# Two adapted layers on one core: B's spread over the partitions and the prologue rebuilt, x of pairs 0 and 1 split by GpSimd

**Profile.** How to read it: one execution, slowest core, us unless ns; L and a number is a source line. 1 busy time by engine, 2 the same in 40 slices (tenths; PEclk the granted TensorE clock), 3 DMA queues, 4 the chain that set the end, 5 groups by cost and what they waited for, 6 DMA issues and landing times.

```text
span 138.9 us, 1894 instructions
## 1 busy us (share of the span) xinstructions
PE 119.7 (86%) x702; PEld 102.3 (74%) x702; DVE 83.6 (60%) x171; ACT 56.7 (41%) x94; POOL 23.8 (17%) x30
## 2 busy tenths in 40 slices
...
GB/s 148 244 405 280 238 362 413 415 41 216 151 215 239 242 300 416 398 182 216 274 254 52 0 0 0 0 5 0 0 0 0 0 5 0 0 0 0 196 328 81
DMA packets 8360, 21.95 MB, mean 158 GB/s; under 512 B 1152, under 2 KB 1536, under 8 KB 8352
## 3 DMA queue, kind: packets, MB, share of 16 engines
...
## 4 chain that ended last, share of the span: by engine, by line
PE 63%; DMA 20%; POOL 4%; issue 3%; ACT 2%; DVE 2%; SPq 2%; POOLq 0%
PE bank L835 57%; DMA b<-b_rows 7%; DMA w_in<-in_W,rows_i 6%; DMA w_in<-in_W 4%; PE bank L872 2%; POOL w_in L338 2%; DMA b_rows<-c_lo 2%; POOL s_c L354 1%; ACT a L418 1%; SPq L293 1%; POOL x_in L353 1%; PE bank L1088 1%; PE bank L843 1%; DVE c_lo L747 0%; DVE a L678 0%
## 5 line engine op out<-in xcount | busy, mean ns | idle before, releaser
L835 PE MATMUL bank<-c_hi,w_hi 128*128 128x256 f32 x64 | 18.9, 295 | 9.3 <-DMA b<-b_rows 9.3
L338 POOL DMA_INDIRECT w_in<-in_W,rows_i x16 | 17.5, 1094 | 37.3 <-DVE w_lo L535 17.6
L535 DVE TENSOR_TENSOR w_lo<-w_in,w_hi 128x1024 fp32r<-128x1024 f32 x16 | 19.3, 1221 | 6.9 <-ACT w_hi L385 6.8
L835 PEld LDWEIGHTS bank<-c_hi,w_hi 128*128 128x128 f32 x64 | 12.9, 202 | 9.7 <-issue 9.6
L835 PE MATMUL bank<-c_lo,w_hi 128*128 128x256 f32 x64 | 18.7, 293 | 0.0
L835 PE MATMUL bank<-c_hi,w_lo 128*128 128x256 f32 x64 | 18.7, 291 | 0.0
L385 ACT CAST w_hi<-w_in 128x1024 fp32r<-128x1024 f32 x16 | 16.2, 1055 | 5.8 <-DMA w_in<-in_W,rows_i 5.8
L586 DVE SCALAR_TENSOR_TENSOR x_in<-bank,middle_t,x_in 128x256 f32<-128x256 f32 x16 | 7.0, 479 | 17.1 <-PE bank L835 17.1
L835 PE MATMUL bank<-m_hi,x_hi 128*128 128x512 f32 (+1 forms) x36 | 13.9, 386 | 0.0
L835 PE MATMUL bank<-w_hi,x_hi 128*128 128x512 f32 x32 | 13.2, 414 | 0.0
L835 PE MATMUL bank<-m_lo,x_hi 128*128 128x512 f32 (+1 forms) x36 | 13.2, 368 | 0.0
...
## 6 DMA issues: line engine op xcount, KB each, us to landing
w_in<-in_W SPq DMA_DIRECT2D x5, 512.0 KB, 6.7
x_in<-in_x SPq DMA_DIRECT2D x4, 512.0 KB, 9.9
...
b_rows<-c_lo SPq DMA_DIRECT2D x1, 512.0 KB, 2.9
```

What stands on the lines that cost most here:

```text
L338: nc.gpsimd.indirect_dma_start(w_in[:, slot, half * h:half * (h + 1)], None, W0, row).then_inc(w_landed[b][h], 16)
L535: nc.vector.tensor_tensor(part(w_lo[:, b % 2], h), raw(b, h), f32(part(w_hi[:, b % 2], h)), ALU.subtract).then_inc(w_lo_done, 1)
L835: ins = mm(o, st, mv, start=start and n == 0, stop=stop and n == len(parts) - 1)
```

**Timings so far.**

- three runs: 141.28, 141.63, 142.21 us; median 141.63 us
- the profiled execution: 140.82 us, of which the span shown by the trace is 138.9 us
- TensorE busy: 119.7 us (86%)
- VectorE, ScalarE, GpSimd busy: 83.6 (60%), 56.7 (41%), 23.8 us (17%)
- chain that ended last: PE 63%; DMA 20%; POOL 4%; issue 3%; ACT 2%; DVE 2%; SPq 2%
- DMA: 21.95 MB, mean 158 GB/s

**Task.**

```
# layer 0 (weight W0[id] of each sequence, dense L0_ffn, adapter chosen by start indices)
w = weight[adapter_ids];  c = einsum('bsi,boi->bso', x, w)
y = einsum('bsd,od->bso', c, weight) + bias
lo = einsum('bsr,bor->bso', einsum('bsd,brd->bsr', c, A), Bw) * LORA_SCALE
x = x + y + where(use_lora, lo, 0)
# layer 1
base = einsum('bsi,oi->bso', x, weight) + bias
delta = einsum('bsr,bor->bso', einsum('bsi,bri->bsr', x, a_sel), b_sel)
c = base + scale[:, None, None] * delta
# routed part of layer 1: H = c @ W.T + b, z = c @ A, softmax over 8 experts, top 2,
# gate, p_mix = weights @ LiMEs, out = H + (z * p_mix) @ Bmat * scaling
x = x + out
```

**Change tried.**

1. The spread. The store writes G = 4 copies in the order in which they are needed (three of hi, one of lo; a broadcast source), and one DMA over 128 partitions with 8 KB in a row reads them back. For this the ranks of the adapters are laid out by (second of the pair, rank, pair), which changes the index arithmetic, the transposes that turn A (strided output), and which 32 partitions hold lo. The same for be. The split of B moves up on ScalarE and VectorE.
2. The prologue. The A·LiMEs product moves ahead of m_chunk(0), with five warm-up matmuls for eight; its load is the first on SP's queue. w0_rows moves up on VectorE, GpSimd's wait for W23[2] is dropped, x of pair 1 is loaded behind W1. The order of the small products, and of the splits around them, is changed on TensorE, ScalarE and VectorE.
3. x of pairs 0 and 1 is split into lo by GpSimd, between its loads, and no longer by VectorE.

```diff
+            sp.dma_start(late_t[0:R, 0:width(AL)], al).then_inc(al_landed, 16)
             sp.dma_start(w_in[:, 0, D:2 * D], W23[0][:, D:2 * D]).then_inc(w23_landed[0], 16)
...
-            load_x(1)
...
+            load_x(1)
             sp.dma_start(middle_t[:], middle).then_inc(middle_landed, 16)
+            def spread(parts, rows, stored):
+                src = f32(parts[:, 0]).unsqueeze(1).to_broadcast([P, G - 1, parts.shape[-1]])
+                sp.dma_start(rows[0:G - 1].rearrange("g p d -> p g d"), src).then_inc(stored, 16)
+                sp.dma_start(rows[G - 1], f32(parts[:, 1])).then_inc(stored, 16)
+            def gathered(rows):
+                return rows.rearrange("g (k i) d -> (g k) (i d)", i=NP)
...
-            sp.dma_start(b0_rows, f32(b0_parts)).then_inc(b0_stored, 16)
+            spread(b0_parts, b0_rows, b0_stored)
...
-            for g in range(G):
-                at = slice(2 * RANK * g, 2 * RANK * (g + 1))
-                src = b0_rows.rearrange("(i k) t d -> k i t d", k=2 * RANK)[:, :, B_PART[g]]
-                sp.dma_start(f32(b0[at]), src).then_inc(b0_landed, 16)
+            sp.dma_start(f32(flat(b0[:])), gathered(b0_rows)).then_inc(b0_landed, 16)
...
-            pool.wait_ge(w23_landed[2], 16)
+            def x_low(i):
+                pool.wait_ge(x_hi_done, i + 1)
+                nc.gpsimd.tensor_tensor(x_lo[:, i], x_in[:, i], f32(x_hi[:, i]), ALU.subtract).then_inc(x_lo01_done, 1)
             load_w(0)
...
+            x_low(0)
             load_w(1)
+            pool.wait_ge(adapters_done, 2)
...
             load_w(2)
+            x_low(1)
...
-                return nc.scalar.copy(t[:, :, 0:G - 1], pairs(ps).unsqueeze(2)
-                                      .to_broadcast([P, C * NP, G - 1, 2 * RANK]))
+                return nc.scalar.copy(t[:, :, 1:], pairs(ps).unsqueeze(2).to_broadcast([P, C * NP, G - 1, K2]))
...
+            act.wait_ge(g0_landed, 16)
+            nc.scalar.copy(b0_parts[:, 0], rows0[:, D:2 * D]).then_inc(b0_hi_done, 1)
             w_high(1)
...
-                pe.wait_ge(x_lo_done, i + 1)
+                pe.wait_ge(x_lo01_done if i < 2 else x_lo_done, i + 1 if i < 2 else i - 1)
...
-            for _ in range(8):
+            for _ in range(5):
                 mm(bank[5][:], warm[:], warm[:].unsqueeze(1).to_broadcast([P, C, P]), start=True, stop=True)
+            pe.wait_ge(al_landed, 16)
+            for c in range(C):
+                last = mm(bank[4][:, NE * c:NE * (c + 1)], a_t[:, c], l_t, start=True, stop=True)
+            last.then_inc(al_ready, 1)
```

More of the change, by code:

```diff
@@ L38 @@
 G = 4
-B_PART = (0, 0, 1, 0)
+K2 = 2 * RANK
+REST = slice(4 * RANK, 6 * RANK)
 def width(pack):
@@ L551, in low0_low @@
                     at = slice(S * j, S * (j + 1))
[L552 to L553 removed]
+                    last = nc.vector.scalar_tensor_tensor(low0[REST, at], bank[6][REST, at],
+                                                          block[REST, j:j + 1], f32(low0[REST, at]),
                                                           ALU.mult, ALU.subtract)
@@ L613, in adapter_rows @@
-                step(nc.vector.tensor_copy(part_f[:, 3:4], part_i[:, 3:4]))
+                pair, rank, second, stacked = (part_f[:, n:n + 1] for n in (1, 2, 3, 4))
+                step(nc.vector.scalar_tensor_tensor(count[:, 0:1], pair, 2.0, second, ALU.mult, ALU.add))
+                step(nc.vector.tensor_scalar(block[:, 0:1], stacked, 0.0, None, ALU.is_equal))
+                nc.vector.tensor_scalar(block[:, 1:2], stacked, 1.0, None, ALU.is_equal).then_inc(block_done, 1)
+                nc.vector.scalar_tensor_tensor(adapter_i[:, 1:2], ids_f[:, 0:1], float(RANK), rank,
+                                               ALU.mult, ALU.add).then_inc(adapters_done, 1)
@@ L663, in _ @@
             nc.vector.tensor_tensor(ae_f[:], aet[:, :, NS:], ae_f[:], ALU.add).then_inc(ae_summed, 1)
-            dve.wait_ge(be_hi_done, 1)
-            nc.vector.scalar_tensor_tensor(be_parts[:, 1], bank[4][:], s_c[:], f32(be_parts[:, 0]), ALU.mult,
-                                           ALU.subtract).then_inc(be_done, 1)
-            w_low(2)
+            dve.wait_ge(a0_hi_done, 1)
+            nc.vector.tensor_tensor(a0[:, :, 0], pairs(bank[6][:]), f32(a0[:, :, 1]), ALU.subtract).then_inc(a0_done, 1)
             c0_low(0)
+            for h in range(2):
+                dve.wait_ge(w1_hi_done, h + 1)
+                nc.vector.tensor_tensor(part(w1_lo[:], h), raw("w1", h), f32(part(w1_hi[:], h)),
+                                        ALU.subtract).then_inc(w1_lo_done, 1)
+            c0_low(1)
             dve.wait_ge(bes_saved, 1)
@@ L923, in layer_low1, with turn_rows @@
                 low_rank(bank[7][:, 0:2 * S], a1, i, x_hi[:, i], x_lo[:, i]).then_inc(low1_ready, 1)
-            def turn_rows(o, rows):
+            def turn_rows(o, rows, by_pair):
                 for c in range(C):
-                    last = nc.tensor.transpose(chunk(o[:], c), chunk(rows, c), ident[:])
+                    to = chunk(o[:], c)
+                    last = nc.tensor.transpose(to.rearrange("p (i k) -> p k i", k=K2) if by_pair else to, chunk(rows, c),
+                                               ident[:])
                 return last
@@ L979, in _ @@
             pe.wait_ge(g0_landed, 16)
-            turn_rows(bank[6], rows0[:, 0:D]).then_inc(a0_ready, 1)
+            turn_rows(bank[6], rows0[:, 0:D], True).then_inc(a0_ready, 1)
             layer_a(1)
-            pe.wait_ge(b2_lo_done, 1)
-            parts = []
-            for c in range(C):
-                parts += [(b1_hi[:, c], small_parts[:, c]), (b1_lo[:, c], small_parts[:, c, 0:NS])]
-            wide(bank[7], 0, parts)
-            product(bank[7][0:2 * NS, 2 * NS:2 * NS + 2],
-                    [(small_parts[:, c], b2_parts[:, c]) for c in range(C)]).then_inc(smalls_ready, 1)
             turn_c0(0)
-            turn_rows(bank[5], rows1[:, 0:D]).then_inc(a1_ready, 1)
             for i in range(1, NP):
```

141 lines of the change are left out of this document (65 added, 76 removed).

**Effect.** New time over old: 0.972, so faster.

The changed kernel takes 137.98 us (median of 4 runs, 136.58 to 138.21), the kernel before in the same series 141.67 us (141.28 to 142.21): a ratio of 0.972, interval 0.964 to 0.979. The forecast was 133.9 us in a range of 130.0 to 138.5. The sign and most of the mechanism came as forecast; the gain is 3.7 us and not 6.9 to 7.7. The executions of a kernel scatter, some lying over 1.5% above its quickest; medians and ranges here are over all of them, ratios over the quick ones alone. The profiled execution of the changed kernel took 138.1 us, 136.3 of it span.

What follows compares the result with a forecast made beforehand. B's memory round trip held the kernel until layer_b(0, 0), TensorE after 56 us. turn_c0(2) was to move from 55.56 to 48.7, 6.9 us less: span 138.9 - 6.9 = 132.0, plus 1.92 around it, 133.9 us; range 130.0 to 138.5.

Steps and rivals of the forecast that it cites:

- G: The landing of load g0, from which ScalarE's chain was counted: taken at 26.0 us, ends 25.35 and 28.85.
- the dear price: B's spread, store of 1 MB plus read back: 15.4 us, b0 landing at about G + 17, at no cost until G + 19.6.
- the likeliest one: The likeliest case: a gain of 4.5 to 9 us (131.8 to 136.3 us), chance 0.60.
- The hold of VectorE: x_lo(1) on GpSimd delays VectorE's w_low(2) from G + 5.3 to G + 6.85: 1.55 us, other end 0.
- sum of 132.35 without a hold: The kernel time forecast if w_low(2) on VectorE is not delayed by x_lo(1) on GpSimd; 133.9 us with the delay.
- the rival with its two stops: TensorE's clock falls at stops before turn_c0(0) and inside layer_b(0, 0), about 1.5 us each: 136.9 us, chance 0.13.
- The stop of 2.9 us: TensorE's forecast stop inside layer_b(0, 0), after half of its products, waiting for low0_lo: 2.9 us.
- G + 21.1: Forecast end of low0_lo on VectorE, 0.6 us behind low0_hi; layer_b(0, 0) then had 1.6 us left.
- G + 4.35: End of ScalarE's run of b0_hi, w_high(1), ae_rows, save_c0(0) and x_hi(1), all behind its wait for g0.
- The deeper gain: Rival: x(0) not slowed, x_lo 1.5 us, no hold, g0 landing in 5.0 us; 4.8 us less, 129.1 us, chance 0.15.
- A too slow GpSimd: Rival: x_lo on GpSimd beyond 2.5 us counts twice; gain gone at 5.95 us, 142.9 us at 7; chance 0.06.
- The late spread: Rival: b0 lands last before layer_b(0, 0); trip of 20 us gives 135.8 us, 25 us about 140.8; chance 0.06.

Runs made afterwards that it cites:

- x1_on_dve: The changed kernel with x_lo(1) back on VectorE and x_lo(0) still on GpSimd: 135.52 us, ratio 0.970 to the kernel before.
- x_on_dve: The changed kernel with both x_lo(0) and x_lo(1) back on VectorE: 136.07 us, ratio 0.973 to the kernel before.
- best_pool: The changed kernel, x_lo on GpSimd, ready work moved ahead of b0_hi, low0 copies ahead of the fourth W0 split, b0_lo and ae sum moved earlier: 133.35 us.
- x0_on_dve: The changed kernel with x_lo(0) back on VectorE and x_lo(1) still on GpSimd: 137.14 us, ratio 0.971 to the kernel before.
- g0_first: The changed kernel with g0 issued on GpSimd ahead of x_lo(0) and load_w(1): 136.53 us, the kernel before 142.09.
- busy_pe3: The changed kernel with products of zeros filling all three of TensorE's early stops: 135.69 us, the kernel before 141.62.
- fill_wait: The changed kernel with ae_rows, save_c0(0), x_high(1), w_high(1) ahead of b0_hi on ScalarE, w_low(1) ahead of b0_lo on VectorE: 132.93 us, ratio 0.936 to the kernel before.
- late_b0: The changed kernel with only the split of B put back to its old place, behind the spread of A0: median 138.7 us, from 133.95 to 142.37.
- best_dve: The same as best_pool, but with x_lo(0) and x_lo(1) on VectorE: 132.66 us, the kernel before 141.62.

**Why the prediction was right in its sign and short in its size.**

**What held.** The stop of 9.32 us in front of layer_b(0, 0) is gone, the last wait inside that group is on low0_lo, and b0 is read back by 38.8 (issued at 33.98), far from last. (The trip takes until G + 10.7, where the dear price had about G + 17.) GpSimd's first load is issued at 6.62. x_hi(0) starts at 13.74 (taken: 14.0) and x_lo(0) takes 2.41 us (2.5). turn_c0(0) waits for the ae sum on VectorE; that sum ends at G + 10.4, as taken. What lies behind turn_c0(2) moves as a block: 83.3 us from there to the end before, 84.1 after. The gain of 3.7 us lies inside the range, but in the band of 2 to 4.5 us that had a chance of 0.13, not in the likeliest one. For x_lo on GpSimd the estimate of 2.25 us from the Trainium skill's figure (GPSIMD Engine Reference, section 3.1) is near as well, 7% under the row.

**The hold of VectorE.** I took 1.55 us on w_low(2); the pair of subtractions took 3.63 us where the undisturbed pair in w_low(1) took 2.36, so 1.27. With x_lo(1) on VectorE it is 2.35 again, and the ae sum comes 1.2 us earlier behind b0_hi (x1_on_dve, x_on_dve). The Trainium skill (SBUF — State Buffer, "Who interferes with whom") says that of a VectorE instruction with two SBUF inputs and a GpSimd one that reads SBUF the second to start is blocked until the first ends; the rows of best_pool agree: VectorE's half, begun 0.97 us into x_lo(1), ends 1.08 us after it. The prediction's sum of 132.35 without a hold would have been the wrong branch.

**The first step that failed: G.** g0 landed at 28.1, not 26.0. 0.4 us came from the issue at 20.76 instead of 20.35: load_w(1) took 1.78 us to issue, not 0.94. 1.7 us came from the landing, 7.34 us where I took 5.65, near the lower end, on the ground that W1 and x(1) would be mostly through. The medians of the earlier trace rows were nearer. Part of the 2.1 us is this one execution: in the five kernels with the same order up to g0 it lands 0.7 to 2.1 us later than 26.0. That an earlier issue brings only part of itself back is what x0_on_dve shows, and g0_first that the queue order can bring more.

**The second: the clock.** I had the rival with its two stops, priced it at 1.5 us each, and left it out of the likeliest sum because ScalarE waits anyway. That reason holds for the first stop only, where the fall is hidden behind the ae sum. Behind the second it cost 1.57 us in full (busy_pe3). The stop of 2.9 us stood in my own sum. A stop of that length need not bring a fall (x0_on_dve, 3.06 us), so the fall belonged into the sum with a chance, not at nothing.

**The rest.** low0_lo ended at 49.58, G + 21.5 instead of G + 21.1; from there to turn_c0(2) 2.6 us instead of 1.6, of which 0.77 is the clock. So turn_c0(2) is late by 2.1 + 0.4 + 1.0 = 3.5 us, and with the 0.8 behind it the sum of 133.9 becomes 138.2, against 138.1 measured.

**What I did not see.** The change adds a wait for g0 on ScalarE, and I counted what is queued behind it (G + 4.35), but took that queue as given. ae_rows, save_c0(0), x_high(1) and the second W0 batch were ready or nearly so: ScalarE stood idle for 6.34 us in front of them. fill_wait shows the order to be worth 5 us, more than the whole gain of the change.

**The rivals.** The deeper gain needed four things at once and did not come. A too slow GpSimd is out at 2.41 us. The late spread did not come in the changed kernel, but in late_b0, best_pool and best_dve, where something else was made early or b0 late. Not tested alone is the prologue. The form of the spread is worth about 1.4 us of the round trip in its old place (late_b0), where TensorE still stops 5.83 us for b0; that the stop is gone altogether is the early split.
